# Attention bias loaded to all partitions and added on GpSimd, with idle TensorE products between waits

## The chip, the cores and the metric

The kernel runs on the eight cores of one Trainium2 chip. Each core takes two of the sixteen batches; the weights are the same on all. Time is device microseconds (us) of the slowest core. Where a span is given, it is the time of one core from its first to its last instruction.

## What is computed

The reference, cut to what matters (shapes of one core: x is 2 x 128 x 256, ctx 2 x 128 x 64):

```python
x = x + xattn(layernorm(x), ctx, ctx, Wc, bc)      # 16 heads, 4 groups, softmax, then out @ Wc.T + bc
x = x + ffn(layernorm(x), ...)
# ffn: probs = softmax(xt @ w_router); the best 4 of 128 experts weigh 8 bases
#   basis  = silu(xt @ w_gate) * (xt @ w_up)        # 8 bases of 128
#   out    = (bases mixed by the chosen experts) @ w_down
#   shared = silu(xt @ sg) * (xt @ su) @ shared_w_down
```

## The kernel before

Each core holds its two batches n = 0 and 1 with the 128 rows of a batch on the partitions. Every engine runs one list of steps in an order written out by hand at the end of its block; a step waits on semaphores, and what stands behind it in the same list waits with it.

The head: VectorE takes mean and variance of a batch (`stats_of`, `moments_of`, `variance`) and centers it (`center`, L984, tile `xc`), GpSimd makes the reciprocal root (`rsqrt`, L326), ScalarE and VectorE build the rounded q and its remainder (`normalize_half`, `q_hi` L991, `q_lo` L998), k is split likewise (`k_hi` on ScalarE, `k_lo` L330 on GpSimd). TensorE transposes k and q (`transpose_k` L655, `transpose_q` L667). Ahead of that it runs 18 products of ones (`keep_warm`, L632) whose result nobody reads.

Attention: four units v per batch. `max_scores` (L680) makes scores, `maxima` (L1029) on VectorE takes each row's largest, `transpose_q_max` (L694) moves it with q, `scores` (L709) makes them again with the maximum taken off, `exps` (L487) on ScalarE, `values` (L728), `transpose_values` (L736), `reciprocal` and `divide` on VectorE, `transpose_attn` (L742).

The projection: `transpose_projection` (L646) turns Wc (`wc_sb`) into PSUM bank 7; `sum_projection` (L1010) and `negate_projection_mean` add a column with minus its mean; `evacuate_wcT` writes `wcT_c`. `project` (L753) then gives the projected row and its mean. The bias: one row of 1 KB is loaded (L290), `broadcast_bias` (L637) spreads it over the partitions by a product with ones, `mean_of_bias` (L506) on ScalarE sums it, and `add_bias` (L1004) on VectorE makes `xcb` = xc + bias - mean. Bank 7 is used by the bias first, so `transpose_projection` waits for both `add_bias`. `add_projection` (L1061) makes y = projected + xcb, `transpose_y` (L761) and `y_hi`, `y_lo` give its two halves.

FFN: `route` (L771), and the wide products `gate`, `up`, `shared_in` (all L789), three each for a half of the contraction. Their weights are split into a rounded half (`weight_hi`: pieces 0 and 2 on GpSimd, L346, pieces 1, 3, 4 on ScalarE, L519) and a remainder (`weight_lo` L352 on GpSimd, ten steps); a product waits for its piece of `w_lo`. Then follow the choice of experts, `basis` (L1147), the sums on GpSimd, and the down products (L870, L875).

All loads are issued on SyncE's queue, in the order x[0], ctx, x[1], bias, Wc, the two halves of w_gate, router, w_up, the shared weights and the rest.

Of the kernel before, what the change touches and what calls it, by code (L numbers as in the profile page):

```python
# [23 lines left out]
F32 = mybir.dt.float32  # L24
F32R = mybir.dt.float32r
ALU = mybir.AluOpType
# [3 lines left out]
P = 128  # L30
# [14 lines left out]
def build(nc, x, ctx_in, wc, bc, w_router, w_gate, w_up, w_down, amplitudes, expert_scale,  # L45
# [20 lines left out]
    with ExitStack() as stack:  # L66
# [12 lines left out]
        def f32(ap):  # L79
# [111 lines left out]
        bias_ps, bias_mean_done = sem("bias_ps"), sem("bias_mean_done")  # L191
# [7 lines left out]
        stats_done, moments_done, var_done, rstd_done, centered, xcb_done = (  # L199
            sem("stats_done"), sem("moments_done"), sem("var_done"), sem("rstd_done"), sem("centered"), sem("xcb_done"))  # L200
# [9 lines left out]
            sems("rec_done"), sems("attn_done"), sem("mean_in_done"), sem("x1_mean_done"))  # L210
# [75 lines left out]
        def _(sp):  # L286
# [3 lines left out]
            sp.dma_start(bias_row[:, :], bc.rearrange("(a d) -> a d", a=1)).then_inc(bias_loaded, 16)  # L290
# [7 lines left out]
            load_weights(2, w_gate, 1)  # L298
            sp.dma_start(router_sb[:, :, :], w_router.rearrange("(c p) n -> p c n", p=P)).then_inc(router_loaded, 16)
# [16 lines left out]
        def _(pool):  # L316
# [80 lines left out]
            copy_values(0)  # L397
# [27 lines left out]
            sum_first_half(1)  # L425
# [4 lines left out]
        def _(act):  # L430
# [137 lines left out]
            normalize_half(0)  # L568
            normalize_half(1)
            q_again(0)  # L570
# [35 lines left out]
            copy_logits(0)  # L606
            weight_hi(3)
            tanh_shared(0)
            y_hi(1)
            tanh(0, 1)  # L610
            copy_logits(1)
            exp_logits(0)
            tanh(0, 0)
            copy_chosenT(0)
            evacuate_sT(0)
            tanh_shared(1)
            split_shared_hi(0)
            exp_logits(1)
            evacuate_sT(1)
            tanh(1, 0)  # L620
            copy_chosenT(1)
            split_shared_hi(1)
            tanh(1, 1)
            evacuate_zT(0)
            evacuate_zT(1)

        @block.tensor
        def _(pe):
# [696 lines left out]
```

## Time and profile before

| | us |
|---|---|
| median of 3 runs | 52.6 (52.48 to 53.31) |
| the profiled execution, time | 52.61 |
| its span on the slowest core (core 1) | 50.8 |
| busy there: PE, DVE, ACT, POOL | 45.0, 33.7, 28.1, 28.4 |

In the views PE is TensorE, PEld its weight loads, DVE is VectorE, ACT ScalarE, POOL GpSimd, SP SyncE; a q behind a name is that engine's queue. L12 is line 12 of the kernel. "a <- b" is an output tile and its inputs, and xN counts instructions; where several follow each other in one row, the time is that of all of them. The granted clock (PEclk) is a share of 2.4 GHz: 0.50 is the lower level, 1.2 GHz.

### The profile page before, as it was taken

What the parts mean: (1) busy time and instruction counts of PE and PEld (TensorE: products, weight loads), DVE (VectorE), ACT (ScalarE), POOL (GpSimd) and SP (SyncE); (2) the same over time, 40 slices, a digit from 0 to 9 for tenths busy, and PEclk for the clock granted to TensorE, in tenths of its full rate; (3) what the DMA queues carried; (4) which work ended last, traced back from release to release, by engine and by line L of the source; (5) the groups of instructions that cost most, each with busy time, mean ns of one, the idle gap of its engine ahead of it and who ended that gap; (6) DMA issues with size and microseconds to landing.
All of it is one profiled execution on the core that took longest, in us unless ns stands there. A gap on an engine that the chain in (4) does not pass through costs nothing.

```text
span 50.8 us, 960 instructions; the slowest of 8 cores (47.2 to 50.8 us)
## 1 busy us (share of the span) xinstructions
PE 45.0 (89%) x267; PEld 35.0 (69%) x267; DVE 33.7 (66%) x122; ACT 28.1 (55%) x66; POOL 28.4 (56%) x38
## 2 busy tenths in 40 slices
PE   3997499999899998899899999997999999999700
PEld 3662488759699593774296887883887788999400
DVE  2972768889987797304354089799889987880520
ACT  4803760774395999696995775564672641502000
POOL 3103604369999975900059999998640088880000
PEclk9999999999999999999999999999999999999999
DMA  0425899999988300000000000000000000000032
GB/s 0 131 68 179 100 163 190 339 393 408 364 243 260 111 6 13 0 0 0 6 0 0 0 0 0 0 0 0 0 0 0 0 13 0 0 0 0 0 120 86
DMA packets 3734, 4.06 MB, mean 80 GB/s; under 512 B 785, under 2 KB 2706, under 8 KB 3730
## 3 DMA queue, kind: packets, MB, share of 16 engines
q1 hardware_dynamic: 3730, 4.01, 26.9%
q8 instruction: 2, 0.03, 0.3%
q14 instruction: 2, 0.02, 0.1%
HBM read 3.75 MB, written 0.26 MB: 79 GB/s over the span
## 4 chain that ended last, share of the span: by engine, by line
PE 63%; DVE 12%; ACT 6%; DMA 6%; issue 4%; POOL 2%; SPq 1%; ACTq 0%; POOLq 0%
PE bank L789 23%; PE bank L680 7%; DMA ctx_sb<-in_ctx 6%; PE bank L667 5%; ACT probs L487 4%; PE bank L709 3%; PE bank L870 3%; DVE q_parts L1029 3%; PE bank L694 2%; PE bank L728 2%; PE bank L637 2%; PE bank L858 2%; PE bank L753 2%; PE bank L875 2%; PE bank L771 2%
## 5 line engine op out<-in xcount | busy, mean ns | idle before, releaser
L352 POOL TENSOR_TENSOR w_lo<-w_all,w_hi 128x512 fp32r<-128x512 f32 x10 | 12.7, 1286 | 4.4 <-ACT w_hi L519 4.4
L789 PE MATMUL bank<-w_hi,yT_hi 128*128 128x512 f32 (+1 forms) x22 | 9.4, 428 | 0.0
L789 PE MATMUL bank<-w_hi,yT_lo 128*128 128x512 f32 (+1 forms) x22 | 8.2, 374 | 0.0
L789 PE MATMUL bank<-w_lo,yT_hi 128*128 128x512 f32 (+1 forms) x22 | 8.2, 374 | 0.0
L1029 DVE TENSOR_REDUCE q_parts<-bank 128x4 fp32r<-128x512 f32 x8 | 5.2, 686 | 0.9 <-PE bank L680 0.7
L487 ACT ACTIVATE probs<-bank 128x512 f32<-128x512 f32 x8 | 4.7, 599 | 1.2 <-PE bank L709 1.1
L680 PE MATMUL bank<-kT,qT 128*128 128x256 f32 x16 | 4.8, 407 | 0.1
L1147 DVE SCALAR_TENSOR_TENSOR bases<-bank,coeff,gated 128x128 f32<-128x128 f32 x16 | 4.5, 343 | 0.4 <-PE bank L789 0.4
L789 PEld LDWEIGHTS bank<-w_hi,yT_lo 128*128 128x128 f32 x22 | 4.1, 188 | 0.8
L632 PE MATMUL bank<-const-bfloat16-1.0 128*128 128x256 bf16 x18 | 4.0, 414 | 0.8 <-PEq L1312 0.8
L789 PEld LDWEIGHTS bank<-w_hi,yT_hi 128*128 128x128 f32 x22 | 4.2, 189 | 0.7 <-DVE bases L1147 0.2
L789 PEld LDWEIGHTS bank<-w_lo,yT_hi 128*128 128x128 f32 x22 | 4.2, 190 | 0.4
L709 PE MATMUL bank<-q_maxT,kT 128*128 128x256 f32 x16 | 4.1, 354 | 0.0
L680 PEld LDWEIGHTS bank<-kT,qT 128*128 128x128 f32 x16 | 3.4, 272 | 0.9 <-issue 0.9
L547 ACT ACTIVATE tanh_g<-bank,rstd 128x512 f32<-128x512 f32 x4 | 2.7, 686 | 2.1 <-PE bank L789 2.1
L346 POOL TENSOR_TENSOR w_hi<-w_all,const-float32-1.0 128x1024 fp32r<-128x1024 f32 x2 | 3.8, 1938 | 0.0
L632 PEld LDWEIGHTS bank<-const-bfloat16-1.0 128*128 128x128 bf16 x18 | 2.5, 142 | 1.8 <-issue 0.7
L476 ACT ACTIVATE qT<-bank 128x512 fp32r<-128x512 f32 x3 | 1.8, 598 | 2.9 <-PE bank L667 2.9
L709 PEld LDWEIGHTS bank<-q_maxT,kT 128*128 128x128 f32 x16 | 2.8, 222 | 0.8 <-issue 0.6
L519 ACT ACTIVATE w_hi<-w_all 128x1024 fp32r<-128x1024 f32 x3 | 3.2, 1069 | 0.0
L481 ACT ACTIVATE q_maxT<-bank 128x512 fp32r<-128x512 f32 x4 | 2.4, 596 | 1.2 <-PE bank L694 1.2
L998 DVE TENSOR_TENSOR q_parts<-normed,q_parts 128x128 fp32r<-128x128 f32 x4 | 2.9, 739 | 0.2 <-ACT normed L467 0.2
(133 smaller groups left out, 102.3 us busy)
## 6 DMA issues: line engine op xcount, KB each, us to landing
w_all<-in_L_ffn_w_gate SPq DMA_DIRECT2D x2, 512.0 KB, 7.6
w_all<-in_L_ffn_w_up SPq DMA_DIRECT2D x2, 512.0 KB, 8.9
rows<-in_x SPq DMA_DIRECT2D x2, 128.0 KB, 3.1
wc_sb<-in_L_xattn_Wc SPq DMA_DIRECT2D x1, 256.0 KB, 4.6
w_all<-in_L_ffn_shared_w_gate SPq DMA_DIRECT2D x1, 256.0 KB, 7.7
w_all<-in_L_ffn_shared_w_up SPq DMA_DIRECT2D x1, 256.0 KB, 8.7
down_sb<-in_L_ffn_shared_w_down SPq DMA_DIRECT2D x1, 256.0 KB, 7.4
out<-out_sb SPq DMA_DIRECT2D x2, 128.0 KB, 1.8
```

Of the source, the lines that this page charges most:

```text
L346: nc.gpsimd.tensor_tensor(piece(w_hi, i), piece(w_all, i), nc.const_aps.tensor(1.0, [P, KC, W], F32), ALU.mult).then_inc(w_hi_done[i], 1)
L352: nc.gpsimd.tensor_tensor(piece(w_lo, i)[:, c, :], piece(w_all, i)[:, c, :], f32(piece(w_hi, i)[:, c, :]), ALU.subtract).then_inc(w_lo_don ...
L487: nc.scalar.activation(probs[n][v][:, :, :].rearrange("t x s -> t (x s)"), ps_score[v % 2][:, :], ACT.Exp, scale=SCORE_SCALE).then_inc(pro ...
L519: nc.scalar.activation(piece(w_hi, i), piece(w_all, i), ACT.Copy).then_inc(w_hi_done[i], 1)
L547: nc.scalar.activation(tanh_g[half][n][:, :], ffn_bank(n, "gate", half)[:, :], ACT.Tanh, scale=rstd2[n][:, 1:2]).then_inc(tanh_done[half][ ...
L632: nc.tensor.matmul(dst[:, 0:W // 2], ones[:, 0:P], ones[:, 0:W // 2], start=True, stop=True)
L680: t = nc.tensor.matmul(ps_max[p][:, 2 * T * j:2 * T * (j + 1)], qT[n][:, h, 2 * p + j, :], kT[:, n, h, :, :].rearrange("r a t -> r (a t)") ...
L709: t = nc.tensor.matmul(ps_score[p][:, 2 * S * a:2 * S * (a + 1)], kT[:, n, h, a, :], q_maxT[n][:, h, 2 * p:2 * p + 2, :].rearrange("r j s ...
L789: t = nc.tensor.matmul(ffn_bank(n, what, half)[:, 0:width], l[n][:, c, :], r[:, c, col:col + width], start=(c == 0 and i == 0), stop=(c == ...
L998: nc.vector.tensor_tensor(q_place(n, h, 1), half_of(normed[n], h), f32(q_place(n, h, 0)), ALU.subtract).then_inc(q_lo_done[n], 2)
L1029: nc.vector.tensor_reduce(places[:, p, :, :, 3 * DH], ps_max[p][:, :].rearrange("s (j a t) -> s j a t", a=2, t=T), AX.X, ALU.max).then_inc ...
L1147: nc.vector.scalar_tensor_tensor(out=bases[n][:, k, :], in0=src, scalar=coeff[n][:, k:k + 1], in1=gated[half][n][:, i * I:(i + 1) * I], op ...
```

## The change

- The bias is loaded to all 128 partitions (`bias_bc`, 128 KB), behind the gate weights instead of ahead of Wc. `broadcast_bias` is gone. `mean_of_bias` now reads `bias_bc` and a new `center_bias` on ScalarE makes `bias_c` = bias - mean; both stand later in ScalarE's list. `add_bias` is on GpSimd.
- `transpose_projection` waits only for Wc and the identity and stands further ahead.
- `weight_hi` on GpSimd waits for the last `q_lo` of batch 1 as well. `copy_values(0)`, which waits for ctx, stands behind `rsqrt` instead of ahead of it.
- TensorE's idle products are 17 + 3 + 2 + 2 + 6 instead of 18.
- The lists of all engines are put in another order. Of batch 1, `transpose_attn(1, 0)` and `project(1, 0)` now stand ahead of `route(0)`.

The diff, cut: left out are semaphore declarations, and the part of each list that lies behind the attention stage (there steps change places, none is added).

```diff
--- before.py
+++ after.py
@@ -84,9 +84,10 @@
         ident_r = sb("ident_r", [P, P], F32R)
         ones = nc.const_aps.tensor(1.0, [P, W], mybir.dt.bfloat16)
         neg_half = sb("neg_half", [P, 2])
-        bias_row = sb("bias_row", [1, D])
+        bias_bc = sb("bias_bc", [P, D])
+        bias_c = sb("bias_c", [P, D])
         bias_share = sb("bias_share", [P, D])
-        bias_mean = sb("bias_mean", [P, 1])
+        neg_bias_mean = sb("neg_bias_mean", [P, 1])
         wc_sb = sb("wc_sb", [P, KC, D])
         wc_sum = sb("wc_sum", [P, KC])
         wcT_c = sb("wcT_c", [P, KC, D + 1])
...
@@ -287,7 +289,6 @@
             sp.dma_start(rows[:, 0, :], x[0]).then_inc(x_loaded[0], 16)
             sp.dma_start(ctx_sb[:, :, :], ctx_in.rearrange("b t d -> t b d")).then_inc(ctx_loaded, 16)
             sp.dma_start(rows[:, 1, :], x[1]).then_inc(x_loaded[1], 16)
-            sp.dma_start(bias_row[:, :], bc.rearrange("(a d) -> a d", a=1)).then_inc(bias_loaded, 16)
             sp.dma_start(wc_sb[:, :, :], wc.rearrange("(m p) d -> p m d", p=P)).then_inc(wc_loaded, 16)

             def load_weights(i, src, half):
@@ -296,6 +297,7 @@

             load_weights(0, w_gate, 0)
             load_weights(2, w_gate, 1)
+            sp.dma_start(bias_bc[:, :], bc.partition_broadcast(P)).then_inc(bias_loaded, 16)
             sp.dma_start(router_sb[:, :, :], w_router.rearrange("(c p) n -> p c n", p=P)).then_inc(router_loaded, 16)
             load_weights(1, w_up, 0)
...
@@ -343,6 +345,7 @@

             def weight_hi(i):
                 pool.wait_ge(w_loaded[i], 16)
+                pool.wait_ge(q_lo_done[1], 4)
...
+
+            def add_bias(n):
+                pool.wait_ge(bias_step, 2)
+                pool.wait_ge(centered, n + 1)
+                nc.gpsimd.tensor_tensor(xcb[n][:, :], bias_c[:, :], xc[n][:, :], ALU.add).then_inc(xcb_done[n], 1)
...
-            copy_values(0)
             rsqrt(0)
             k_lo(0)
             k_lo(1)
             rsqrt(1)
+            copy_values(0)
             q_again(0)
             q_again(1)
+            copy_values(1)
             weight_hi(0)
             weight_hi(2)
-            copy_values(1)
-            weight_lo(2, 0)
             weight_lo(0, 0)
             weight_lo(0, 1)
+            weight_lo(2, 0)
+            add_bias(0)
             split_router_lo()
             weight_lo(2, 1)
+            add_bias(1)
             weight_lo(4, 0)
+            rsqrt2(0)
             weight_lo(4, 1)
+            weight_lo(3, 0)
             weight_lo(1, 0)
-            rsqrt2(0)
-            weight_lo(3, 0)
-            split_down_lo()
+            weight_lo(3, 1)
             weight_lo(1, 1)
             rsqrt2(1)
-            weight_lo(3, 1)
-            split_shared_lo(0)
+            split_down_lo()
             sum_to_four(0)
             sum_to_two(0)
             sum_to_one(0)
+            split_shared_lo(0)
             sum_first_half(1)
             sum_to_one(1)
             split_shared_lo(1)
...
@@ -502,9 +512,14 @@

             def mean_of_bias():

-                act.wait_ge(bias_ps, 1)
-                nc.scalar.activation(bias_share[:, :], ps_w[:, 0:D], ACT.Copy, scale=1.0 / D,
-                                     accum_out=bias_mean[:, 0:1]).then_inc(bias_mean_done, 1)
+                act.wait_ge(bias_loaded, 16)
+                nc.scalar.activation(bias_share[:, :], bias_bc[:, :], ACT.Copy, scale=-1.0 / D,
+                                     accum_out=neg_bias_mean[:, 0:1]).then_inc(bias_step, 1)
+
+            def center_bias():
+                act.wait_ge(bias_step, 1)
+                nc.scalar.activation(bias_c[:, :], bias_bc[:, :], ACT.Identity, bias=neg_bias_mean[:, 0:1]
+                                     ).then_inc(bias_step, 1)
...
@@ -566,62 +581,63 @@
             k_hi(0)
             k_hi(1)
             normalize_half(0)
+            q_again(0)
             normalize_half(1)
-            q_again(0)
             q_again(1)
             evacuate_kT(0)
             evacuate_qT(0, 1)
             evacuate_kT(1)
             normalize_second()
-            mean_of_bias()
             evacuate_q_max(0, 0)
             evacuate_qT(1, 0)
-            evacuate_qT(1, 1)
+            evacuate_wcT()
             exps(0, 0)
             exps(0, 1)
             evacuate_q_max(0, 1)
-            evacuate_wcT()
+            evacuate_qT(1, 1)
             evacuate_values(0, 0)
             exps(0, 2)
             exps(0, 3)
+            evacuate_q_max(1, 0)
+            mean_of_bias()
+            evacuate_values(0, 1)
+            exps(1, 0)
+            evacuate_attnT(0, 0)
+            exps(1, 1)
+            evacuate_q_max(1, 1)
+            evacuate_attnT(0, 1)
+            center_bias()
+            evacuate_values(1, 0)
+            exps(1, 2)
+            square_amplitudes()
             split_router_hi()
-            evacuate_q_max(1, 0)
-            evacuate_values(0, 1)
-            evacuate_q_max(1, 1)
-            evacuate_attnT(0, 0)
-            exps(1, 0)
-            evacuate_attnT(0, 1)
-            exps(1, 1)
-            exps(1, 2)
             exps(1, 3)
-            evacuate_values(1, 0)
             y_hi(0)
-            square_amplitudes()
+            evacuate_attnT(1, 0)
+            evacuate_values(1, 1)
             weight_hi(4)
-            evacuate_values(1, 1)
+            weight_hi(3)
+            evacuate_attnT(1, 1)
+            copy_logits(0)
             weight_hi(1)
-            evacuate_attnT(1, 0)
-            evacuate_attnT(1, 1)
+            exp_logits(0)
+            y_hi(1)
+            tanh_shared(0)
...
-            def broadcast_bias():
-
-                pe.wait_ge(bias_loaded, 16)
-                nc.tensor.matmul(ps_w[:, 0:D], nc.const_aps.tensor(1.0, [1, P], F32), bias_row[:, :], start=True, stop=True
-                                 ).then_inc(bias_ps, 1)
-
             def transpose_projection():
                 pe.wait_ge(wc_loaded, 16)
-                pe.wait_ge(bias_mean_done, 1)
-                pe.wait_ge(xcb_done, 2)
+                pe.wait_ge(ident_made, 1)
                 for c in range(KC):
                     for m in range(KC):
                         t = nc.tensor.transpose(ps_w[:, c * D + m * P:c * D + (m + 1) * P],
@@ -875,76 +884,79 @@
                 nc.tensor.matmul(ps_out[n][:, 0:D], zT[n][:, :], down_sb[:, 0, :], start=False, stop=True
                                  ).then_inc(out_ps, 1)

-            keep_warm(18, bank[3])
...
+            keep_warm(17, bank[5])
+            pe.wait_ge(rstd_done, 1)
+            keep_warm(3, bank[5])
             pe.wait_ge(const_made, 1)
             transpose_k(0)
+            keep_warm(2, bank[5])
             transpose_q(0, 0)
             transpose_k(1)
+            keep_warm(2, bank[5])
+            transpose_q(0, 1)
             max_scores(0, 0)
-            transpose_q(0, 1)
+            transpose_projection()
             max_scores(0, 1)
-            broadcast_bias()
-            max_scores(0, 2)
+            keep_warm(6, bank[5])
             transpose_q_max(0, 0)
             transpose_q(1, 0)
+            max_scores(0, 2)
             max_scores(0, 3)
+            scores(0, 0)
+            scores(0, 1)
             transpose_q(1, 1)
-            scores(0, 0)
-            transpose_projection()
-            scores(0, 1)
+            max_scores(1, 0)
             transpose_q_max(0, 1)
-            max_scores(1, 0)
             max_scores(1, 1)
             values(0, 0)
             scores(0, 2)
+            scores(0, 3)
+            transpose_q_max(1, 0)
             max_scores(1, 2)
-            scores(0, 3)
             max_scores(1, 3)
-            transpose_q_max(1, 0)
             transpose_values(0, 0)
             values(0, 1)
+            scores(1, 0)
             transpose_attn(0, 0)
+            scores(1, 1)
+            transpose_values(0, 1)
             transpose_q_max(1, 1)
-            transpose_values(0, 1)
-            scores(1, 0)
-            scores(1, 1)
+            project(0, 0)
             transpose_attn(0, 1)
-            project(0, 0)
+            values(1, 0)
             scores(1, 2)
             project(0, 1)
+            transpose_values(1, 0)
             scores(1, 3)
-            values(1, 0)
             transpose_y(0)
+            transpose_attn(1, 0)
             values(1, 1)
-            transpose_values(1, 0)
+            project(1, 0)
             route(0)
+            transpose_values(1, 1)
+            gate(0, 0, 0)
             gate(0, 1, 0)
-            transpose_values(1, 1)
-            transpose_attn(1, 0)
-            gate(0, 0, 0)
             transpose_attn(1, 1)
-            project(1, 0)
+            gate(0, 0, 1)
+            project(1, 1)
             shared_in(0, 0)
-            project(1, 1)
-            shared_in(0, 1)
             gate(0, 1, 1)
             transpose_y(1)
-            gate(0, 0, 1)
+            shared_in(0, 1)
+            up(0, 1, 0)
+            route(1)
             up(0, 0, 0)
-            route(1)
...
-                dve.wait_ge(mean_in_done, n + 1)
+                dve.wait_ge(mean_in_done[n], 1)
                 nc.vector.tensor_scalar(x1_mean[n][:, :], ps_y[n][:, D:D + 1], -1.0, mean_in[n][:, 0:1], ALU.mult, ALU.add
                                         ).then_inc(x1_mean_done, 1)

             def add_projection(n):
                 dve.wait_ge(y_ps, n + 1)
-                dve.wait_ge(xcb_done, 2)
+                dve.wait_ge(xcb_done[n], 1)
                 nc.vector.tensor_tensor(y[n][:, :], ps_y[n][:, 0:D], xcb[n][:, :], ALU.add).then_inc(y_done, 1)

...
             q_hi(0, 0)
             q_hi(0, 1)
             q_lo(0, 0)
+            stats_of(1)
             q_lo(0, 1)
-            stats_of(1)
+            moments_of(1)
             evacuate_qT_first(0)
-            moments_of(1)
-            evacuate_qT_first(1)
             variance(1)
             center(1)
+            evacuate_qT_first(1)
             maxima(0, 0)
             q_hi(1, 0)
             maxima(0, 1)
             q_hi(1, 1)
             q_lo(1, 0)
+            sum_projection()
             q_lo(1, 1)
-            add_bias(0)
-            add_bias(1)
+            negate_projection_mean()
             maxima(0, 2)
             maxima(0, 3)
-            sum_projection()
-            negate_projection_mean()
             maxima(1, 0)
             maxima(1, 1)
-            mean_of_inputs(0)
             maxima(1, 2)
-            maxima(1, 3)
             reciprocal(0, 0)
             divide(0, 0)
+            maxima(1, 3)
+            mean_of_inputs(1)
             reciprocal(0, 1)
             divide(0, 1)
+            mean_of_inputs(0)
+            mean_of_residual(0)
             add_projection(0)
-            mean_of_residual(0)
+            reciprocal(1, 0)
+            divide(1, 0)
+            stats2_of(0)
             y_lo(0)
-            stats2_of(0)
-            reciprocal(1, 0)
             moments2_of(0)
```

## Rows read from the trace of the kernel before

**Rows 1.** The cores' view: span and mean granted TensorE clock of each core.
```profile
core 0: 48.9 us, clock 0.964
core 1: 50.8 us, clock 0.999
core 3: 47.2 us, clock 1.000
core 5: 47.3 us, clock 0.964
core 6: 50.5 us, clock 0.932
```

**Rows 2.** Lines 998 and 346 on core 1: duration ns least/median/longest, first and last start.
```profile
L998 DVE TENSOR_TENSOR q_parts<-normed,q_parts x4: 292/344/1977, 5.9 to 11.1; 128x128 fp32r<-128x128 f32 x4
L346 POOL TENSOR_TENSOR w_hi<-w_all,const-float32-1.0 x2: 1935/1938/1941, 11.0 to 12.9; 128x1024 fp32r<-128x1024 f32 x2
```

**Rows 3.** The same two lines on core 3.
```profile
L998 DVE TENSOR_TENSOR q_parts<-normed,q_parts x4: 279/292/341, 5.6 to 10.0; 128x128 fp32r<-128x128 f32 x4
L346 POOL TENSOR_TENSOR w_hi<-w_all,const-float32-1.0 x2: 1894/1894/1895, 10.8 to 12.7; 128x1024 fp32r<-128x1024 f32 x2
```

**Rows 4.** TensorE's timeline on core 0: start, duration, instruction, [idle before].
```profile
9.87 0.47 PE L680 MATMUL bank<-kT,qT 128*128 128x256 f32 x2
11.43 0.72 PE L667 MATMUL bank<-ident_r,q_parts 128*128 128x128 f32 x4 [1.10 <-issue]
11.95 0.76 PE L709 MATMUL bank<-q_maxT,kT 128*128 128x256 f32 x2
```

**Rows 5.** Core 0 by stretch: length, PE, PEld, DVE, ACT, POOL busy, PEclk, DMA.
```profile
12.00:13.00 1.00, 1.00 (x7) 1.00 (x6) 1.00 (x3) 0.75 (x2) 1.00 (x1) 0.50 0.97 285
```

**Rows 6.** TensorE's timeline on core 1, the slowest.
```profile
0.78 4.00 PE L632 MATMUL bank<-const-bfloat16-1.0 128*128 128x256 bf16 x18 [0.78 <-PEq L1312]
5.79 0.72 PE L655 MATMUL bank<-ident_r,k_parts 128*128 128x128 f32 x4 [1.02 <-POOL k_parts L330]
9.57 1.22 PE L637 MATMUL bank<-bias_row,const-float32-1.0 1*128 1x256 f32 x2
10.72 0.80 PE L680 MATMUL bank<-kT,qT 128*128 128x256 f32 x2
18.06 0.40 PE L709 MATMUL bank<-q_maxT,kT 128*128 128x256 f32 x2
28.09 0.61 PE L753 MATMUL bank<-wcT_c,attnT 128*128 128x257 f32 x2
35.28 0.33 PE L778 MATMUL bank<-ident_f,chosen 128*128 128x128 f32 x1 [0.37 <-DVE chosen L1110]
```

**Rows 7.** TensorE's timeline on core 6, in the head.
```profile
4.83 0.72 PE L655 MATMUL bank<-ident_r,k_parts 128*128 128x128 f32 x4
...
6.89 0.48 PE L680 MATMUL bank<-kT,qT 128*128 128x256 f32 x2
```

**Rows 8.** GpSimd's timeline on core 1.
```profile
4.60 0.24 POOL L336 COPY v_ones<-ctx_sb 128x64 f32<-128x64 f32 x1 [3.08 <-DMA ctx_sb<-in_ctx]
4.80 0.56 POOL L326 TENSOR_TENSOR rstd<-var_eps,neg_half 128x1 f32<-128x1 f32 x1
5.33 0.59 POOL L330 TENSOR_TENSOR k_parts<-ctx_sb,k_parts 128x64 fp32r<-128x64 f32 x2
...
19.61 0.72 POOL L358 TENSOR_TENSOR router_lo<-router_sb,router_hi 128x256 fp32r<-128x256 f32 x1 [0.87 <-ACT router_hi L511]
...
35.11 1.28 POOL L352 TENSOR_TENSOR w_lo<-w_all,w_hi 128x512 fp32r<-128x512 f32 x1
```

**Rows 9.** VectorE's timeline on core 3.
```profile
10.25 0.86 DVE L1004 SCALAR_TENSOR_TENSOR xcb<-bank,bias_mean,xc 128x256 f32<-128x256 f32 x2
```

**Rows 10.** Tile wc_sb on core 1: its load's issue on SyncE's queue, and time to landing.
```profile
L291 SPq DMA_DIRECT2D wc_sb<-in_L_xattn_Wc x1: 390/390/390, 2.6 to 2.6; - x1
...
DMA to landing us min/median/max: 4.6/4.6/4.6
```

More of the change, by code:

```diff
@@ L190, in build @@
         consts_made = sem("consts_made")
-        bias_ps, bias_mean_done = sem("bias_ps"), sem("bias_mean_done")
+        bias_step = sem("bias_step")
         router_hi_done, router_lo_done = sem("router_hi_done"), sem("router_lo_done")
@@ L198, in build @@
         w_lo_done = [sem(f"w_lo_done{i}") for i in range(5)]
-        stats_done, moments_done, var_done, rstd_done, centered, xcb_done = (
-            sem("stats_done"), sem("moments_done"), sem("var_done"), sem("rstd_done"), sem("centered"), sem("xcb_done"))
+        stats_done, moments_done, var_done, rstd_done, centered = (
+            sem("stats_done"), sem("moments_done"), sem("var_done"), sem("rstd_done"), sem("centered"))
+        xcb_done = sems("xcb_done")
         normed_done = sems("normed_done")
@@ L586, in _ @@
             exps(0, 3)
-            split_router_hi()
-            evacuate_q_max(1, 0)
-            evacuate_values(0, 1)
-            evacuate_q_max(1, 1)
-            evacuate_attnT(0, 0)
-            exps(1, 0)
-            evacuate_attnT(0, 1)
-            exps(1, 1)
-            exps(1, 2)
+            evacuate_q_max(1, 0)
[10 more added lines that the diff above has]
+            square_amplitudes()
+            split_router_hi()
             exps(1, 3)
-            evacuate_values(1, 0)
             y_hi(0)
-            square_amplitudes()
+            evacuate_attnT(1, 0)
+            evacuate_values(1, 1)
             weight_hi(4)
-            evacuate_values(1, 1)
+            weight_hi(3)
+            evacuate_attnT(1, 1)
+            copy_logits(0)
             weight_hi(1)
-            evacuate_attnT(1, 0)
-            evacuate_attnT(1, 1)
-            split_down_hi()
[L606 to L614, printed above, removed]
+            exp_logits(0)
+            y_hi(1)
+            tanh_shared(0)
+            tanh(0, 0)
+            copy_logits(1)
+            tanh(0, 1)
+            copy_chosenT(0)
+            exp_logits(1)
+            split_down_hi()
+            tanh_shared(1)
             evacuate_sT(0)
-            tanh_shared(1)
+            copy_chosenT(1)
             split_shared_hi(0)
-            exp_logits(1)
-            evacuate_sT(1)
             tanh(1, 0)
-            copy_chosenT(1)
-            split_shared_hi(1)
             tanh(1, 1)
             evacuate_zT(0)
+            evacuate_sT(1)
+            split_shared_hi(1)
             evacuate_zT(1)
@@ L954, in _ @@
             transpose_mixed()
+            transpose_shared(1)
             up_quarter(1, 1, 0)
@@ L998, in q_lo @@
                 nc.vector.tensor_tensor(q_place(n, h, 1), half_of(normed[n], h), f32(q_place(n, h, 0)), ALU.subtract).then_inc(q_lo_done[n], 2)
-            def add_bias(n):
-                dve.wait_ge(bias_mean_done, 1)
-                dve.wait_ge(centered, n + 1)
-                nc.vector.scalar_tensor_tensor(out=xcb[n][:, :], in0=ps_w[:, 0:D], scalar=bias_mean[:, 0:1], in1=xc[n][:, :],
-                                               op0=ALU.subtract, op1=ALU.add).then_inc(xcb_done, 1)
             def sum_projection():
@@ L1220, in _ @@
             q_lo(1, 0)
+            sum_projection()
             q_lo(1, 1)
-            add_bias(0)
-            add_bias(1)
+            negate_projection_mean()
             maxima(0, 2)
             maxima(0, 3)
-            sum_projection()
-            negate_projection_mean()
             maxima(1, 0)
             maxima(1, 1)
-            mean_of_inputs(0)
             maxima(1, 2)
-            maxima(1, 3)
             reciprocal(0, 0)
             divide(0, 0)
+            maxima(1, 3)
+            mean_of_inputs(1)
             reciprocal(0, 1)
             divide(0, 1)
+            mean_of_inputs(0)
+            mean_of_residual(0)
             add_projection(0)
-            mean_of_residual(0)
+            reciprocal(1, 0)
+            divide(1, 0)
+            stats2_of(0)
             y_lo(0)
-            stats2_of(0)
-            reciprocal(1, 0)
             moments2_of(0)
-            divide(1, 0)
             reciprocal(1, 1)
-            mean_of_inputs(1)
-            divide(1, 1)
-            best_logits(0)
-            variance2(0)
-            add_projection(1)
-            mean_of_residual(1)
-            half_reciprocal(0)
-            stats2_of(1)
-            keep_four(0)
-            mark_four(0)
-            gate_shared(0)
-            negate_top(0)
-            y_lo(1)
-            moments2_of(1)
             add_powers()
@@ L1262, in _ @@
             invert_powers()
+            variance2(0)
+            divide(1, 1)
+            best_logits(0)
+            keep_four(0)
+            mean_of_residual(1)
+            add_projection(1)
+            mix_powers()
+            negate_top(0)
+            mark_four(0)
+            choose(0)
+            half_reciprocal(0)
+            y_lo(1)
+            stats2_of(1)
+            gate_shared(0)
+            guard_sum(0)
+            moments2_of(1)
             shared_basis(0)
-            mix_powers()
+            invert_sum(0)
             variance2(1)
+            best_logits(1)
             gate(0, 1)
-            choose(0)
-            best_logits(1)
             gate(0, 0)
+            keep_four(1)
+            half_reciprocal(1)
+            weigh(0)
             negate_top(1)
-            guard_sum(0)
-            half_reciprocal(1)
-            invert_sum(0)
-            weigh(0)
-            gate_shared(1)
-            shared_basis(1)
-            keep_four(1)
             mark_four(1)
+            choose(1)
+            guard_sum(1)
             for k in range(0 * HALF_K, (0 + 1) * HALF_K):
                 basis(0, k)
-            choose(1)
             for k in range(1 * HALF_K, (1 + 1) * HALF_K):
@@ L1284, in _ @@
             gate(1, 0)
-            guard_sum(1)
             invert_sum(1)
+            gate_shared(1)
+            shared_basis(1)
             weigh(1)
```

22 lines of the change are left out of this document (10 added, 12 removed).

## Prediction

> **What bounds the kernel now.** I read the cores' view first. One program ran on eight cores with equal work, and the spans reach from 47.2 to 50.8 us [rows 1]: the time is that of the worst core, so the question is what the good cores were spared. Two things differ.
>
> First, the subtraction q_lo of batch 1. Its four instructions have a median of some 300 ns, but on core 1 the longest took 1977 ns; it began at 11.1, when GpSimd's weight_hi had begun at 11.0, and lasted as long as that did (1938 ns) [rows 2]. On core 3 weight_hi began at 10.8, after the last q_lo at 10.0, and no q_lo took over 341 ns [rows 3]. The long one stands on six of eight cores; the two without it, 3 and 5, are the two fastest. TensorE's timeline on core 0 shows what follows: transpose_q of batch 1 is held 1.10 us [rows 4]. VectorE's queue behind q_lo (add_bias, the maxima) waits too.
>
> Second, TensorE's clock. In that stretch the view by stretches of core 0 gives PEclk 0.50, the lower of two levels, 1.2 GHz [rows 5], and a pair of 256-column products takes 0.76 us there against 0.47 before the wait [rows 4]. Core 1's granted clock reads 0.999 in the mean [rows 1], yet its pair at 10.72 took 0.80 and the one at 18.06 took 0.40 [rows 6]: by its durations it ran at the lower level through the whole head and most of attention. What it did before: 18 idle products to 4.78, then 1.02 us of nothing, waiting for k_lo [rows 6]. Core 6 had k_lo 1 us earlier, went on at 4.83 with hardly a gap, and its pair at 6.89 took 0.48: high level [rows 7]. It fell later, behind its own long q_lo.
>
> From route on TensorE runs nearly without idle time (the largest gap is the 0.37 at 35.28 [rows 6]), so whatever attention gains there reaches the end.
>
> **The change, part by part,** summed from core 1's 50.8 us.
>
> *The wait of weight_hi for the last q_lo.* The overlap of rows 2 can't happen. Cores 0 and 5 have the same mean clock, 0.964, and differ by the long q_lo: 48.9 - 47.3 = 1.6 us [rows 1], close to 1977 - 341 ns [rows 2, 3]. Bounds: 0 (on core 1 TensorE at the lower level is in arrears by itself) to -1.6; I take -1.6, as VectorE's queue holds the maxima. Behind the new wait in GpSimd's queue stand both weight_hi, all w_lo and add_bias; it costs at most the time by which q_lo ends after 11.0, priced below with GpSimd. The Trainium skill, in SBUF — State Buffer, "Who interferes with whom", has the same as a rule: VectorE with two inputs in SBUF and GpSimd reading SBUF exclude each other for a whole instruction. By it add_bias on GpSimd could itself hold up VectorE. VectorE has no two-input step left in SBUF in that stretch, so the sum stays.
>
> *The clock.* Core 1 less core 3 is 3.6 us; less 1.6 for q_lo, 2.0 are left for the clock and a slightly later ctx. Now 17 + 3 idle products at 4.00/18 = 0.22 us run to 0.78 + 20 x 0.22 = 5.2 us, where k_lo is ready (next part), so the gap of 1.02 us [rows 6] closes as on core 6 [rows 7]; the 1.10 us hold of rows 4 is gone; 2 + 2 + 6 more products fill waits. Bounds: 0 to -2.0. One of eight cores will likely still fall once; I take half, -1.0.
>
> *The head on GpSimd.* copy_values(0) waits for ctx until 4.60, and rsqrt (0.56) stands behind it, then k_lo at 5.33 [rows 8]. Moved, rsqrt runs while ctx is on its way, and 0.24 + 0.53 = 0.77 us leave the path to TensorE's 5.79. k_lo then waits for k_hi, about 0.2 us: -0.6 (bounds 0 to -0.77). copy_values is hidden behind q_hi's wait.
>
> *The bias.* Its product is two passes, 1.22 us at the low level [rows 6]; the two add_bias on VectorE are 0.86 [rows 9], between q_lo and the maxima. Both go. sum_projection comes ahead of the last q_lo instead, which gives back most of it where VectorE sets the pace. -0.4 (0 to -0.86). On GpSimd add_bias is priced by router_lo, same shape: 0.72 each [rows 8]. On ScalarE center_bias is one more short step between exponentials, about 0.3, and mean_of_bias stays. In SyncE's queue Wc is issued one place earlier. It landed 4.6 us after an issue at 2.6, so at 7.2 [rows 10]; transpose_projection now wants it at about that time. Taken as hidden; uncovered it would hold max_scores by up to 0.5. The 128 KB for the bias delay the router and w_up loads, which are read many us later: 0.
>
> *TensorE's order.* transpose_attn(1, 0) and project(1, 0) now run before route(0), where the trace shows TensorE waiting on exponentials: some 0.6 us for L753 x2 [rows 6], plus the 0.37 gap, which a new order may close. -0.4 (0 to -0.9).
>
> *The idle products.* Twelve more than before. Three stand in the wait for k_lo, two and two between transposes, six in the wait for the second maxima: hidden while these waits are as long. At 0.22 us, ten exposed would be 2.2. I take +0.3 (0 to 2.2).
>
> *GpSimd's queue.* Add_bias adds 2 x 0.72 ahead of w_lo of piece 4, and the first waits for center_bias on ScalarE; down_lo moves behind the last w_lo, which returns 1.3. Before, the last w_lo started at 35.11 and ended at 36.4 [rows 8], about a microsecond ahead of its product. As attention ends earlier, that slack goes first. +0.3 (0 to 1.5).
>
> Sum: 50.8 - 1.6 - 1.0 - 0.6 - 0.4 - 0.4 + 0.3 + 0.3 = 47.4 us. Outside the span lie 52.61 - 50.8 = 1.8 us: 49.2 us, against the profiled execution's own 52.61; the median of the runs is 52.6, so no correction.
>
> **Rivals.**
>
> *All of it arrives:* no core falls, idle products wholly hidden: 50.8 - 1.6 - 2.0 - 0.6 - 0.4 - 0.6 = 45.6, or 47.4 us. For it: cores 3 and 5 stand at 47.2 already. Against: eight cores must all keep the clock. Chance 0.18.
>
> *The clock stays low on one core.* Then the clock term is 0 and more of the idle products is exposed (five, 1.1 us): 50.8 - 1.6 - 0.6 - 0.4 - 0.4 + 1.1 + 0.3 = 49.2, or 51.0 us. For it: core 1 was busy from 5.79 on and stayed low to about 16. Chance 0.16. The Trainium skill (TensorE: Matmul & The Clock Gate, "PE-mode transpose") speaks for it: transposes do not count as activity in the same way, and the head is mostly transposes. By that rule core 6 should not have risen at about 6.7; it did [rows 7], so the trace so far goes against it.
>
> *GpSimd becomes the bound.* Ten w_lo of 1.28 us, two weight_hi of 1.94 and 1.4 us of add_bias are 18.1 us in a queue that now starts at q_lo's end. If that is 1 us late, or center_bias is, each product of `up` waits for its w_lo, and 1.2 us more are lost: 50.4 us. Chance 0.12; it lies inside the forecast's range.
>
> *Slower.* At the low level on one core TensorE itself is the pace from 5.2 on, as on core 1 before, so freeing VectorE brings nothing. All twelve idle products are then paid, 2.6 us, and the bias product returns 1.2, the head 0.6: +0.8. It turns into a loss over 2% (1.05 us) once the low level also lasts three more pairs of products than now, at 0.4 us each [rows 6]: 50.8 + 0.8 + 1.2 = 52.8, or 54.6 us. Against: more products should raise the clock sooner, not later. Chance 0.07.
>
> *Hidden anyway:* something I don't see ends attention at the same time, and only the head's 0.6 stays: 52.0 us. Chance 0.07.
>
> **How the numbers follow.** The forecast, 49.2, has a chance of 0.40, with a range of its own of 48.2 to 50.3. Adding the neighbours on both sides (47.4, 50.4 and 51.0) gives 47.4 to 51.4, with about 0.16 outside. What a measurement of this kernel can tell from no change is about 2%, 1.05 us. Faster by more (below 51.55): 0.85. Within 2%: 0.08. Slower: 0.07.
>
> **What would show it.** No q_lo over 0.4 us on any core, and a first transpose_k at about 5.2 instead of 5.79. Spans of the eight cores closer together, within some 1.5 us, the pairs of L680 at 0.5 us on most cores. add_projection no longer behind VectorE's bias steps; route(0) about 3 us earlier on the worst core. Wrong: pairs at 0.76 on a core through 12 us (the clock), w_lo as what `up` waited for (GpSimd), a wait for Wc, or a route that starts no earlier although the head does.

## The result, and the profile after

The changed kernel takes 49.43 us (median of 6 runs, 49.19 to 49.49) against 52.7 us for the kernel before: ratio 0.937, 95% interval 0.933 to 0.940. The forecast was 49.2 us. The profiled execution took 49.4 us, and its slowest core's span is 47.3 us. All ratios here leave out executions in which one die ran slower or which took over 1.5% more than the kernel's fastest, so a ratio can lie below that of the medians.

The cores' view after, to be read against [rows 1]:

```profile
core 0: 47.3 us, clock 0.993
core 1: 46.7 us, clock 1.000
core 2: 46.2 us, clock 0.994
core 3: 46.9 us, clock 0.993
core 4: 47.1 us, clock 1.000
core 5: 47.3 us, clock 0.993
core 6: 46.7 us, clock 1.000
core 7: 46.7 us, clock 1.000
```

Before, the spans reached from 47.2 to 50.8; now from 46.2 to 47.3. The best cores hardly moved (47.2 and 47.3 before; the median of the eight is 46.8 now). The kernel became faster because its bad cores became like its good ones. That is more than I forecast for the clock, and less than I forecast for everything else.

Lines 1011 (q_lo) and 349 (weight_hi) on core 0 after, answering [rows 2]:

```profile
L1011 DVE TENSOR_TENSOR q_parts<-normed,q_parts x4: 281/284/293, 5.4 to 10.2; 128x128 fp32r<-128x128 f32 x4
L349 POOL TENSOR_TENSOR w_hi<-w_all,const-float32-1.0 x2: 1892/1892/1893, 10.6 to 12.5; 128x1024 fp32r<-128x1024 f32 x2
```

The longest q_lo takes 293 ns where one took 1977, and weight_hi starts behind it.

The timeline of core 0 after (start, duration, instruction, idle before), TensorE first, then VectorE, ScalarE and GpSimd:

```profile
4.90 0.82 PE L648 MATMUL bank<-const-bfloat16-1.0 128*128 128x256 bf16 x3 [0.34 <-POOL rstd L328]
5.37 0.69 PE L664 MATMUL bank<-ident_r,k_parts 128*128 128x128 f32 x4
...
7.28 0.47 PE L689 MATMUL bank<-kT,qT 128*128 128x256 f32 x2
...
9.33 0.54 PE L703 MATMUL bank<-ident_r,q_parts 128*128 128x128 f32 x4 [0.22 <-DVE q_parts L1035]
...
22.42 0.41 PE L780 MATMUL bank<-router_hi,yT_hi 128*128 128x128 f32 x1
...
29.89 0.30 PE L780 MATMUL bank<-router_hi,yT_hi 128*128 128x128 f32 x1 [0.49 <-DVE yT_lo L1071]
...
26.89 1.32 DVE L1195 TENSOR_SCALAR mix<-power,power_rec,escale 128x8 f32<-128x8 f32 x1
...
20.44 0.21 ACT L530 ACTIVATE amp_sq<-amp 128x16 f32<-128x16 f32 x1 [0.83 <-DMA escale<-in_L_ffn_expert_scale]
...
18.70 0.72 POOL L361 TENSOR_TENSOR xcb<-bias_c,xc 128x256 f32<-128x256 f32 x1 [0.62 <-ACT bias_c L521]
...
25.64 6.27 POOL L355 TENSOR_TENSOR w_lo<-w_all,w_hi 128x512 fp32r<-128x512 f32 x5
```

Four things are to be seen. The gap of 1.02 us ahead of transpose_k [rows 6] has shrunk to 0.34 (0.64 at most on the other cores), and the first pair of score products takes 0.47 us, the high level; on all eight cores it takes 0.47 or 0.48. The six idle products cover the wait for the second maxima up to 0.22. route(0) starts at 22.42: three us before core 1 of the kernel before, which began it at 25.48, but not before its core 3, which began at 21.93. And three new waits stand behind the head: 0.83 us of ScalarE for the load of expert_scale, 0.62 us of GpSimd for center_bias, and a `mix` of eight columns that takes 1.32 us.

The load of expert_scale on the slowest core, its issue and time to landing, before and after:

```profile
L306 SPq DMA_DIRECT2D escale<-in_L_ffn_expert_scale x1: 429/429/429, 9.8 to 9.8; - x1
...
DMA to landing us min/median/max: 7.5/7.5/7.5
```

```profile
L308 SPq DMA_DIRECT2D escale<-in_L_ffn_expert_scale x1: 655/655/655, 9.9 to 9.9; - x1
...
DMA to landing us min/median/max: 10.6/10.6/10.6
```

It was issued at the same time and landed 3.1 us later, at about 20.4. But these are two different cores, 1 and 0. Over all eight the time to landing was 7.4 to 10.1 us before (median 8.0) and 7.9 to 10.6 after (median 8.85), so most of the 3.1 us is the difference between two cores.

What changed on every core is the place of square_amplitudes. It had been moved from behind y_hi(0) to ahead of split_router_hi and exps(1, 3), and runs at 19.3 to 20.4 us where it ran at 21.2 to 24.8. It waits on three of the eight cores: 0.83, 0.71 and 0.59 us on cores 0, 3 and 5. It does not even read expert_scale, only the amplitudes (`amp`). On core 0 that load had long landed, 8.5 us behind its issue at 9.3:

```profile
L307 SPq DMA_DIRECT2D amp<-in_L_ffn_amplitudes x1: 508/508/508, 9.3 to 9.3; - x1
...
DMA to landing us min/median/max: 8.5/8.5/8.5
```

Both loads raise one semaphore, `amp_loaded`, by 16, and square_amplitudes waits for 32. A semaphore of its own for each load would let it start without expert_scale; that was not tried.

### The profile page after: what moved, and what is told of

Read it like the earlier page. It is cut to its first block, busy times and chain, and to the rows that moved or that the text cites. A ratio compares the mean times of both kernels' runs of the same rounds, so it can differ in the third digit from the quotient of the medians.

```text
span 47.3 us, 983 instructions; the slowest of 8 cores (46.2 to 47.3 us)
## 1 busy us (share of the span) xinstructions
PE 41.8 (88%) x277; PEld 32.8 (69%) x277; DVE 31.2 (66%) x120; ACT 28.0 (59%) x67; POOL 29.7 (63%) x40
## 4 chain that ended last, share of the span: by engine, by line
PE 41%; SPq 20%; DMA 20%; DVE 6%; issue 4%; ACT 2%; DVEq 0%; ACTq 0%
PE bank L798 24%; DMA escale<-in_L_ffn_expert_scale 20%; SPq L295 5%; SPq L305 4%; SPq L304 3%; PE bank L780 3%; PE bank L879 3%; DVE mix L1195 3%; PE bank L762 2%; SPq L307 2%; PE bank L867 2%; PE bank L884 2%; PE bank L737 1%; SPq L301 1%; ACT probs L497 1%
## 5 line engine op out<-in xcount | busy, mean ns | idle before, releaser
L648 PE MATMUL bank<-const-bfloat16-1.0 128*128 128x256 bf16 x30 | 6.2, 372 | 0.8 <-PEq L1316 0.8
L648 PEld LDWEIGHTS bank<-const-bfloat16-1.0 128*128 128x128 bf16 x30 | 3.5, 130 | 2.2 <-issue 0.7
L328 POOL TENSOR_TENSOR rstd<-var_eps,neg_half 128x1 f32<-128x1 f32 x2 | 1.2, 600 | 4.2 <-DVE var_eps L993 4.2
L689 PE MATMUL bank<-kT,qT 128*128 128x256 f32 x16 | 3.3, 308 | 0.0
L718 PE MATMUL bank<-q_maxT,kT 128*128 128x256 f32 x16 | 3.3, 315 | 0.0
L1139 DVE SCALAR_TENSOR_TENSOR gated<-tanh_g,bank 128x512 f32<-128x512 f32 x4 | 2.7, 685 | 0.7 <-ACT tanh_g L562 0.7
L718 PEld LDWEIGHTS bank<-q_maxT,kT 128*128 128x128 f32 x16 | 2.3, 189 | 1.2 <-ACT q_maxT L491 1.2
L737 PE MATMUL bank<-probs,v_ones 128*32 128x256 f32 x32 | 2.6, 391 | 0.5 <-ACT probs L497 0.5
```

Source lines behind the costliest of these rows:

```text
L648: nc.tensor.matmul(dst[:, 0:W // 2], ones[:, 0:P], ones[:, 0:W // 2], start=True, stop=True)
L689: t = nc.tensor.matmul(ps_max[p][:, 2 * T * j:2 * T * (j + 1)], qT[n][:, h, 2 * p + j, :], kT[:, n, h, :, :].rearrange("r a t -> r (a t)") ...
L718: t = nc.tensor.matmul(ps_score[p][:, 2 * S * a:2 * S * (a + 1)], kT[:, n, h, a, :], q_maxT[n][:, h, 2 * p:2 * p + 2, :].rearrange("r j s ...
L737: t = nc.tensor.matmul(ps_pv[h][at:at + VW, 0:2 * S], v_ones[n][:, 2 * h + a, :], probs[n][2 * h + p][:, 2 * a:2 * a + 2, :].rearrange("t ...
```

## Experiments

Each was timed beside the kernel before on the same chip, and every timed execution gives the span of all eight cores. The last column counts the core spans over 48.5 us in all executions, which separates held-up cores from the others:

```
kernel                                median us   ratio (95%)            over 48.5 us
before (three jobs)                   52.8-53.2   1                      198 of 280 cores
+ wait                                52.98       1.002 (0.997-1.007)    42 of 80
+ idle products                       52.05       0.986 of the medians   20 of 32
+ rsqrt first                         52.58       0.984 (0.974-0.995)    23 of 32
+ wait, rsqrt first                   52.53       0.981 (0.970-0.992)    20 of 40
+ wait, idle products                 52.66       0.990 of the medians   13 of 32
+ wait, idle products, rsqrt first    50.40       0.938 (0.928-0.948)     2 of 32
changed kernel                        49.43       0.937 (0.933-0.940)     0 of 48
changed kernel, another chip          50.06       0.936 (0.929-0.943)     0 of 48
changed, no wait                      51.13       0.963 (0.952-0.974)     6 of 32
changed, 18 idle products at start    49.91       0.944 (0.939-0.949)     2 of 32
changed, amplitudes later             49.17       0.925 (0.919-0.931)     0 of 48
changed, mix later                    49.19       0.919 (0.909-0.928)     3 of 56
changed, both later                   49.73       0.907 (0.899-0.915)     1 of 48
```

### The wait alone

```diff
             def weight_hi(i):
                 pool.wait_ge(w_loaded[i], 16)
+                pool.wait_ge(q_lo_done[1], 4)
```

> The kernel before with one line more: weight_hi on GpSimd also waits for the last q_lo of batch 1. Theory (the overlap of q_lo and weight_hi is a large term of its own, 1.6 us): no q_lo over 0.4 us on any core, 51.0 us, ratio 0.97, and TensorE's hold of 1.1 us before transpose_q of batch 1 is gone. Rival (on the worst core TensorE at the low clock is the pace by itself, so the overlap costs nothing there): no q_lo over 0.4 us, but the worst core stays at 50 us or more of span, 52.4 us, ratio 0.99 to 1.0.

52.98 us against 52.81: nothing. The rival held. Line 999 (q_lo) on core 5, its slowest with 51.3 us, and that core by stretch (as [rows 5]):

```profile
L999 DVE TENSOR_TENSOR q_parts<-normed,q_parts x4: 278/292/394, 6.1 to 11.1; 128x128 fp32r<-128x128 f32 x4
```

```profile
12.00:13.00 1.00, 1.00 (x8) 1.00 (x7) 0.82 (x2) 0.91 (x2) 1.00 (x1) 0.50 0.99 354
```

The long q_lo is gone, the clock is at 0.50, and TensorE is busy all through. Where TensorE is slow itself, it doesn't matter that VectorE has its operand ready earlier. Core 4 of this run says the same: without a long q_lo, but with its pairs at 0.76 to 0.80 us until 14.5, it has 51.1 us, and core 1 of the kernel before, with a long q_lo and the low level as long, has 50.8.

### The changed kernel without the wait

```diff
             def weight_hi(i):
                 pool.wait_ge(w_loaded[i], 16)
-                pool.wait_ge(q_lo_done[1], 4)
```

> The changed kernel without the wait of weight_hi for q_lo. Theory (the wait carries 1.6 us): one q_lo lasts some 1.97 us on those cores where weight_hi starts before it, 51.0 us, and some cores fall to PEclk 0.50 behind the hold. Rival (q_lo now comes so much earlier than the gate weights land, that nothing overlaps): 49.4 us, no long q_lo.

51.13 us. Its ratio is 0.963 against 0.937 with the wait. The difference is 2.6% of 52.7, or 1.4 us (0.8 to 2.0 by the intervals): the theory held, within 0.2 us of the term. The cores of this one execution say the same. Six have a long q_lo (1930 to 1937 ns) and spans of 47.8 to 49.2 us; cores 5 and 7 have none, and 45.9 and 46.8 us. The same line is worth nothing in the old kernel and 1.4 us in the new one. Line 1010 (q_lo) on core 2 of this run, and its timeline:

```profile
L1010 DVE TENSOR_TENSOR q_parts<-normed,q_parts x4: 284/288/1937, 5.0 to 10.0; 128x128 fp32r<-128x128 f32 x4
```

```profile
12.07 0.50 PE L675 MATMUL bank<-ident_r,q_parts 128*128 128x128 f32 x4 [0.85 <-issue]
12.84 0.47 PE L688 MATMUL bank<-kT,qT 128*128 128x256 f32 x2 [0.27 <-DVE q_parts L1034]
```

```profile
14.00:15.00 1.00, 1.00 (x10) 0.20 (x8) 0.73 (x2) 1.00 (x3) 1.00 (x2) 0.56 1.04 319
```

The hold is back with 0.85 us, and on this core, alone of the eight, the clock falls to the lower level in the stretch from 14 to 15. The other five with a long q_lo stayed high and are late all the same, so the hold costs time by itself.

### The idle products, taken away and alone

The changed kernel with 18 at the start and no others:

```diff
-            keep_warm(17, bank[5])
-            pe.wait_ge(rstd_done, 1)
-            keep_warm(3, bank[5])
+            keep_warm(18, bank[5])
...
-            keep_warm(2, bank[5])
...
-            keep_warm(2, bank[5])
...
-            keep_warm(6, bank[5])
```

> The changed kernel with the idle products of the old one: 18 at the start, none between the waits. Theory (the idle products carry the clock, 1 to 2 us): at least one core runs pairs of the first score product at 0.76 us, spans spread by 1.5 us or more, 50.6 to 51.5 us. Rival (the clock holds by the closed gap and the missing hold alone, and the twelve products are dead weight): all cores high, 49.2 to 49.4 us.

49.91 us: 0.7% of 52.7 or 0.4 us more than with them (0.1 to 0.7 by the intervals), between the two guesses. One execution of four took 53.45. Its spans do spread (45.9 to 47.9 in the profiled one), and core 3 shows why:

```profile
5.57 0.72 PE L664 MATMUL bank<-ident_r,k_parts 128*128 128x128 f32 x4 [0.79 <-POOL k_parts L332]
...
7.61 0.76 PE L689 MATMUL bank<-kT,qT 128*128 128x256 f32 x2
```

Low level in the first scores, as the theory said. But it was high by the third group of score products (four in 0.70 us at 11.21), so the loss is less than I expected. The products are no dead weight. Whether they also prevent an execution like the one at 53.45, where three cores have a mean clock of 0.93 to 0.97, four executions can't show; the changed kernel had none in twelve.

The kernel before with the new idle products:

```diff
-            keep_warm(18, bank[3])
+            keep_warm(17, bank[5])
+            pe.wait_ge(rstd_done, 1)
+            keep_warm(3, bank[5])
             pe.wait_ge(const_made, 1)
             transpose_k(0)
+            keep_warm(2, bank[5])
             transpose_q(0, 0)
             transpose_k(1)
+            keep_warm(2, bank[5])
             max_scores(0, 0)
...
             max_scores(0, 2)
+            keep_warm(6, bank[5])
             transpose_q_max(0, 0)
```

> The kernel before with the idle products of the changed one (17, wait for rsqrt, 3, 2, 2 and 6 ahead of the first transpose_q_max), nothing else. Theory (they raise the clock earlier, but the long q_lo stays and holds TensorE): 51.6 us, ratio 0.98. Rival (they do all of it): 49.5 us. Other rival (the gap to k_lo stays as copy_values is still ahead of rsqrt, the clock stays low, the products are paid): 53.5 us.

52.05 against 52.81 us, or 0.8 us: slower than the theory's 51.6, but nearer to it than to either rival. The products alone don't do it, but the cores of the profiled execution show what they do. None of the eight falls to the lower level once it is high. The three without a long q_lo, 0, 3 and 4, have 47.0 to 47.6 us; the five with one have 48.7 to 50.2. With the clock held, the long q_lo sets the time.

### rsqrt ahead of copy_values, alone and with the wait

```diff
-            copy_values(0)
             rsqrt(0)
             k_lo(0)
             k_lo(1)
             rsqrt(1)
+            copy_values(0)
```

> The kernel before with only rsqrt(0), k_lo and rsqrt(1) put ahead of copy_values(0) on GpSimd. Theory (0.6 us come off the start of transpose_k, but the worst core stays at the low clock with a long q_lo): first transpose_k at about 5.2 instead of 5.79 on the slowest core, 52.2 us, ratio 0.99. Rival (closing the gap behind the idle products raises the clock on all cores): 51.0 us.

> The kernel before with the wait of weight_hi and rsqrt ahead of copy_values(0), with its old 18 idle products. Theory (without more products some core stays low, so the worst core doesn't gain): 52.0 us, ratio 0.985. Rival (the closed gap alone holds the clock): 50.5 us.

52.58 us against 52.98, and with the wait 52.53 against 53.19. Both times the theory was nearer: some core stays low. Its 5.2 us for transpose_k missed on the slowest core of the first, core 7. There TensorE still stood 1.24 us ahead of transpose_k, which began at 6.02, as ctx came late.

### Two of three, and all three

These two kernels take the lines of the single edits above, put together: the wait and the idle products, and those with rsqrt first as well.

> The kernel before with the wait of weight_hi and the idle products, rsqrt still behind copy_values(0). Theory (the wait pays once the clock is high): 50.8 us, ratio 0.96, cores at the high clock at 47.0 us of span. Rival (without the head a core stays low in its first score products and the worst core keeps 49.5 us): 51.5 us.

52.66 against 53.19 us; both guesses were too fast. On core 4 (50.4 us):

```profile
5.82 0.51 PE L633 MATMUL bank<-const-bfloat16-1.0 128*128 128x256 bf16 x3 [1.50 <-POOL rstd L326]
...
9.08 0.76 PE L681 MATMUL bank<-kT,qT 128*128 128x256 f32 x2
```

Three of the idle products wait for rsqrt. While copy_values(0) stands ahead of it and waits for ctx, they come 1.50 us late and make the gap they should fill. The clock, still high behind the gap (the three take 0.51 us), is low by the scores. Cores 0 and 3 have such a gap too, of 1.22 and 1.59 us, and these three are the slowest, with 48.8, 49.2 and 50.4 us. The other five have no gap there and 46.6 to 47.5.

> The kernel before with three parts of the change at once: the wait of weight_hi for q_lo, the idle products, and rsqrt ahead of copy_values(0). Bias path, projection and all later orders are the old ones. Theory (wait and clock are each worth little without the other, and together nearly all of the gain): all cores high, no long q_lo, 49.9 us. Rival (the new order and the bias path carry half): 51.3 us or more.

Together: 50.4 us against 52.98, and 2 of 32 spans over 48.5 us. The ratio is 0.938, the same as for the whole change, but it rests on two of the four executions; the medians alone give 0.951. The theory was nearer than the rival. Alone or in pairs these edits gave 0 to 2%, together 5 to 6%. The bias path and all the new orders, which were not tried by themselves, add in sum nothing that the ratio can show. They may add evenness: this kernel ran from 49.72 to 52.48 us, the changed one within 0.3 on one chip and 0.7 on another. In the execution of 52.48, core 1 had waited 1.06 us for k_lo and its pair at 9.04 took 0.76.

### What the new orders cost

> The changed kernel itself, unaltered, as the measure for its neighbours of this job. 49.4 us, all cores high in the head; the wait of square_amplitudes for expert_scale stands on some cores and not on others.

This is the changed kernel unaltered. 50.06 us and ratio 0.936 on a chip where the kernel before takes 53.19. On its slowest core the wait for expert_scale was 1.31 us.

square_amplitudes behind y_hi(0):

```diff
-            square_amplitudes()
             split_router_hi()
             exps(1, 3)
             y_hi(0)
+            square_amplitudes()
```

> The changed kernel with square_amplitudes on ScalarE behind y_hi(0), as before, instead of ahead of split_router_hi. In the profile of the changed kernel it waits 0.83 us for the load of expert_scale (lands at 20.42), and router_hi and exps(1, 3) with it. Theory (this wait is on the path): route(0) 0.8 us earlier, 48.7 us. Rival (another wait, for y or router_lo on GpSimd, ends just behind it): 49.2 to 49.4 us.

49.17 us is the rival's time, but the kernel before was slower on this chip as well. By the ratio, 0.925 against 0.937, the move is worth 0.6 us (0.3 to 1.0 by the intervals), nearer the theory's 0.8. The way the theory gave for it is not shown: route(0) came at 22.18 on the slowest core, 0.24 us earlier and not 0.8.

mix_powers behind y_lo(1):

```diff
-            mix_powers()
             negate_top(0)
...
             y_lo(1)
+            mix_powers()
```

> The changed kernel with mix_powers on VectorE moved behind y_lo(1). In the profile of the changed kernel it took 1.32 us for 8 columns while GpSimd ran w_lo without a break, between add_projection(1) and negate_top(0), and route(1) came 0.49 us late. Theory (it waits for the end of a w_lo): negate_top and exp_logits(0) come 1.2 us earlier, the 0.49 gap goes, 48.9 us. Rival (the gap moves to the wait for coeff): 49.4 us.

49.19 us, ratio 0.919: 0.9 us (0.4 to 1.5 by the intervals), but with three of seven executions at 50.5 to 51.9. Both moves:

> The changed kernel with both moves: square_amplitudes behind y_hi(0), mix_powers behind y_lo(1). Theory (two waits one behind the other, for the load and for GpSimd's w_lo, each on the path): 48.5 us, ratio 0.915. Rival (the two overlap, or GpSimd's w_lo queue sets the pace once route comes earlier): 49.0 us.

Ratio 0.907, against 0.936 for the changed kernel in the same job: the two gains, 1.2% and 1.8%, add up. This ratio rests on two of six executions, at 48.36 and 48.55 us. In the other four one or two cores came late, with 47.7 to 49.3 us, and the median of all six is 49.73 against 50.06. Over all executions the median core has 46.1 us against 47.0. So the moves make a core some 0.9 us faster, and a single late core often takes that back; why it is late was not looked into. The timeline on core 2, the slowest with 46.2 us:

```profile
26.40 0.20 DVE L1102 TENSOR_SCALAR neg_top<-top,rstd 128x1 f32<-128x1 f32 x1
...
28.32 0.55 DVE L1195 TENSOR_SCALAR mix<-power,power_rec,escale 128x8 f32<-128x8 f32 x1
```

negate_top follows add_projection(1) without the 1.32 us, no gap stands before route(1), and mix waits where nobody waits for it. At best this version takes 48.36 us, where the changed kernel's best is 49.19.

## Why the prediction was right, and where it wasn't

The total was met within 0.3 us, but by errors that cancel: that is luck. The two causes, the held q_lo and the clock, are confirmed. From core 1's 50.8 us:

- **The wait of weight_hi, -1.6.** It holds in the changed kernel: 1.4 us. The lower bound, 0 because TensorE at the low level is in arrears by itself, is exactly what the old kernel shows. The step took one of these for the likelier; it is the clock that decides between them.
- **The clock, -1.0.** Mis-sized. No core falls: no span is over 48.5 us in 96, where I had let one of eight cores fall. If the wait is given its 1.6 and the clock its whole 2.0, 50.8 - 1.6 - 2.0 = 47.2, and 47.3 was measured. Then the other terms sum to +0.1, not to the -0.8 that I gave them.
- **The head, the bias and TensorE's order, -0.6, -0.4 and -0.4.** Mis-sized as a sum. A good core should have gone from 47.2 to 46.4; the median is 46.8, and route(0) on core 0 starts at 22.42. In 35 further executions of the kernel before, the best core has 46.6 us in the median, so a good core gained nothing that can be seen. With the two moves above the median core has 46.1. How the small gains split among the three was not measured.
- **The loads behind the bias, 0.** This step failed. I called w_up and router "read many us later" and didn't look at expert_scale. square_amplitudes, which waits for it through the shared semaphore, had been moved ahead and now runs some 2 to 4 us earlier: moving it back is worth 0.6 us. Whether the 128 KB of the bias delay that load at all was not tried; the medians over the cores differ by 0.85 us.
- **The 0.37 gap "which a new order may close".** It didn't: 0.37 to 0.50 us stand ahead of route(1) on all eight cores, 0.49 on core 0. With mix moved away the gap is gone. Moving mix away is worth 0.9 us.
- **The idle products, +0.3.** This cost was not measured by itself. Taking the twelve away costs 0.4 us, so what they bring to the clock is more than what they cost.
- **GpSimd's queue, +0.3.** Its w_lo ran from 25.64 to 31.9 without a break, but no gap of core 0's TensorE is put down to it. It cost in another place: mix ended each time with the w_lo that was running (last section).

Of the rivals, "all of it arrives" was nearer than the forecast in its mechanism (no core falls) and further in its time. "The clock stays low on one core" is what the kernels with one or two of the parts do. The Trainium skill's rule in TensorE: Matmul & The Clock Gate, "PE-mode transpose", that transposes don't count as activity in the same way, was not decided: in the kernel with the wait and the idle products the clock of core 4 fell among transposes, but behind a gap as well, and core 6 of the kernel before rose among them [rows 7].

## What to carry to other kernels

Compare the cores of one run before anything else: the two that lacked the defect showed the time to be had, 47.2 and 47.3 us, and all eight have 46.2 to 47.3 now. Where the clock of TensorE and a late operand both hold a core up, test the cures together, since each alone may measure as nothing. When a step is moved forward in a queue, look up everything that its wait counts, the small loads too, and give loads with different readers different semaphores. And look for small VectorE steps that take as long as GpSimd's: move them to where nobody waits for them.

## What was not expected of the hardware

A tensor_scalar of 8 columns from SBUF to SBUF on VectorE (mix) took 1.32 us on core 0 while GpSimd ran w_lo without a break, and 0.55 us in the place it was moved to, where GpSimd ran w_lo without a break as well. GpSimd's steps around it, in the changed kernel (core 0) and with both moves (core 2):

```profile
L355 POOL TENSOR_TENSOR w_lo<-w_all,w_hi x2: 1291/1291/1291, 26.9 to 28.1; 128x512 fp32r<-128x512 f32 x2
L355 POOL TENSOR_TENSOR w_lo<-w_all,w_hi x2: 1292/1300/1309, 27.5 to 28.8; 128x512 fp32r<-128x512 f32 x2
```

mix began at 26.89 with the first of these and ended at 28.21, as the next began. With both moves it began at 28.32, in the midst of one, and ended at 28.87, again as the next began. In the kernel before it took 0.86 to 0.89 us on all cores; on core 3 it ended at 30.69, and the w_lo begun at 29.38 took 1.29. So its length is what is left of GpSimd's step: with one tensor input it waits like q_lo with two. Not every small step does: negate_top, a tensor_scalar of one column, took 0.20 us at 26.40 with both moves, during the w_lo begun at 26.3. The Trainium skill, SBUF — State Buffer, "Who interferes with whom", has tensor_scalar among the steps that can take the shared ports, when their operands meet its conditions; the rows of mix agree, if the waiting is put down to that. A load of 512 bytes took from 7.4 to 10.6 us from issue to landing, and differed by 2.7 us between the cores of each profiled execution, before and after.
